# Six-block transformer core on eight Trainium2 cores: residual sums moved into PSUM, a norm applied as a product with a diagonal matrix, and the second attention's keys projected behind the linear attention

## The chip, the cores and the metric

The program runs on the 8 cores of one Trainium2 chip. Each core computes 8 of 64 batches (512 tokens of width 128) and the cores do not communicate. The metric is the device time in microseconds of the slowest core. TensorE (PE), VectorE (DVE), ScalarE (ACT), GpSimd (POOL) and SyncE (SP) each run their own instruction stream, ordered by semaphores.

## The reference

```python
x = x + xattn0(layernorm(x), ctx)                  # cross-attention, 16 heads of 8
x = x + attn0(layernorm(x))                        # the first block that the change touches
x = x + ffn0(layernorm(x))                         # 16 experts, top 2, and a shared expert
x = x + xattn1(layernorm(x), ctx, mask)            # cross-attention with a key mask
x = x + attn1(layernorm(x))                        # self-attention without weights
x = x + ffn1(layernorm(x))                         # 8 experts, top 2, and a shared one, / 3

def attn0(x):                                      # elu features, linear attention
    q, k, v = split(x @ Wqkv + bqkv)
    a = (phi(q) @ (phi(k).T @ v)) / (phi(q) @ sum(phi(k)) + 1e-6)
    x = layer_norm(x + a, g1, b1)
    f = (silu(x @ Wg + bg) * (x @ Wu + bu)) @ Wd + bd
    return layer_norm(x + f, g2, b2)
```

So behind the feed-forward part of attn0 stand two norms, one right behind the other: the block's own (g2, b2) and, after the residual sum with the outer x, the norm of the next block.

## The kernel before, in words

All activations stay in SBUF. x, xn and x1 hold 4 tiles of 128 tokens by 128 features; xnT is the normed input turned, features by 512 tokens. The order of work on every engine is written out by hand in the function `perceiver` (one block for each engine), and everything below is a place in those five lists.

A norm (`Norm`, numbered 0 to 7) is: VectorE takes statistics of each tile (line 194), aggregates them (185) and adds epsilon (188); POOL raises pairs of tiles to the power -0.5 (210); VectorE applies mean and rstd (218); TensorE transposes into bank67 (228); ScalarE copies it out.

- *Linear attention to FFN 0.* TensorE ends the attention, multiplies the down bias with the identity to spread it (1697), and runs 11 filler products (`keep_busy`, line 135, on a constant tile). ScalarE copies that bias, loads the Silu table (1761), and after norm 2's transposes makes xnT (1787) and the high half Xh (1789) with g1 and b1, for two halves of 256 tokens. VectorE makes the low half Xl (1868). TensorE runs 9 fillers and starts the gate (990) and up (994) products of FFN 0. POOL meanwhile adds the spread bias to b1 (1632), scales xn with g1 into x1 (1636) and adds b1 (1638).
- *FFN 0 to FFN 1.* FFN 0 has 3 blocks and writes its result in natural order (1017) into bank01 and bank23. VectorE adds x1 to it (1829), takes norm 3's statistics, centres and scales by g2 (1876), scales by rstd and adds x, to which POOL had added b2 (1882), takes norm 4's statistics and applies it. TensorE beside this projects the keys (259) and values (269) of the second cross-attention between fillers; ScalarE stores the keys (286), VectorE the values (301). Then come norm 4's transposes, four fillers, the router's logits (842), and the router's chain of small instructions on VectorE and ScalarE (882 to 924), whose result is needed by FFN 1. FFN 1's Silu table is loaded after the router's exponentials.
- *FFN 1 to the second attention.* After its last gate and up products FFN 1 runs two fillers, the last down product (1008 to 1010), the natural products (1017), and adds the turned sum (1058). VectorE adds x (1829), norm 5 follows, ScalarE copies xnT (1558), TensorE projects the queries (369), ScalarE stores them (374). POOL adds the output bias to x once norm 5 is applied (1654), clears three small tiles, and then makes the spread queries of units 1 to 7 (328). Seven of the eight units need one; unit 0's is VectorE's.

The changed part of the main list of TensorE, before:

```python
la.tensor(pe, wait_turned_copy(pe, 1))
pe.matmul(core.bank23[:, 0, 0:P], la_bd.broadcast_to([P, P]), ident[:, :], ...)
core.keep_busy(pe, core.bank45[:, 0, :], 11)
norms[2].tensor(pe, ident, lambda eng: eng.wait_ge(la.x1_ready, T))
core.keep_busy(pe, core.bank45[:, 0, :], 9)
...
ffns[0].tensor(pe, linear_block, ident)
```

## Time and profile before

| what | value |
|---|---|
| three runs | 211.28, 212.58, 213.62 us; median 212.58 |
| profiled execution | 211.21 us; spans of its cores 207.8 to 209.3 us |
| span shown (slowest core) | 209.3 us |
| granted TensorE clock | 1.00 on every core |
| busy: PE, DVE, ACT, POOL | 195.1, 145.1, 113.1, 79.3 us |
| weight loads (PEld) | 129.2 us, beside the products |

Times in the views count from the first instruction of the core. A timeline row merges like instructions: its start, the time busy, how many (x), and in brackets how long the engine had been idle before and what ended that. A float32 product is shown as two passes. A pass is issued before the one ahead of it is through, so the spacing of starts, not the mean duration, is what one costs in a row of many. Fillers count as busy.

### The profile page before, as it was taken

What the parts mean: (1) busy time and instruction counts of PE and PEld (TensorE: products, weight loads), DVE (VectorE), ACT (ScalarE), POOL (GpSimd) and SP (SyncE); (2) the same over time, 40 slices, a digit from 0 to 9 for tenths busy, and PEclk for the clock granted to TensorE, in tenths of its full rate; (3) what the DMA queues carried; (4) which work ended last, traced back from release to release, by engine and by line L of the source; (5) the groups of instructions that cost most, each with busy time, mean ns of one, the idle gap of its engine ahead of it and who ended that gap; (6) DMA issues with size and microseconds to landing.
All of it is one profiled execution on the core that took longest, in us unless ns stands there. A gap on an engine that the chain in (4) does not pass through costs nothing. (4 is left out here: it accounts for less than half of the span.)

```text
span 209.3 us, 4383 instructions; the slowest of 8 cores (207.8 to 209.3 us)
## 1 busy us (share of the span) xinstructions
PE 195.1 (93%) x1647; PEld 129.2 (62%) x1647; DVE 145.1 (69%) x378; ACT 113.1 (54%) x207; POOL 79.3 (38%) x82
## 2 busy tenths in 40 slices
PE   8898999899999989999999999988788989999994
PEld 2465666464585757886546666642454768888863
DVE  1568775757349879878545668496655798888881
ACT  2276778265552194674464876536741756455441
POOL 4397579422403268020289566429802000000000
PEclk9999999999999999999999999999999999999999
DMA  5839955500000000000000250000000000000001
GB/s 116 243 93 271 273 172 145 161 0 3 0 0 0 6 0 0 0 0 0 3 0 0 78 155 2 3 0 3 0 3 3 0 0 2 0 0 3 0 0 50
DMA packets 5300, 9.37 MB, mean 45 GB/s; under 512 B 1184, under 2 KB 2592, under 8 KB 5280
## 3 DMA queue, kind: packets, MB, share of 16 engines
q1 hardware_dynamic: 4992, 9.05, 15.2%
q8 instruction: 13, 0.21, 0.4%
q10 hardware_dynamic: 288, 0.05, 0.1%
q14 instruction: 7, 0.06, 0.1%
HBM read 8.83 MB, written 0.26 MB: 43 GB/s over the span
## 5 line engine op out<-in xcount | busy, mean ns | idle before, releaser
L135 PE MATMUL bank<-busy 128*128 128x512 bf16 x132 | 36.3, 402 | 1.0 <-POOL busy L1597 1.0
L1543 POOL TENSOR_TENSOR moe_l<-raw,moe_h 128x768 fp32r<-128x768 f32 (+1 forms) x15 | 26.3, 1760 | 10.3 <-ACT moe_h L1536 10.1
L1088 ACT ACTIVATE work_a<-bank 128x512 f32<-128x512 f32 (+1 forms) x29 | 17.1, 598 | 23.3 <-PE bank L990 23.3
L210 POOL TENSOR_TENSOR rstd<-ve,power 128x2 f32<-128x2 f32 x16 | 11.2, 710 | 42.7 <-DVE ve L188 42.7
L558 DVE TENSOR_REDUCE mneg<-bank 128x8 bf16<-128x1024 f32 x16 | 19.6, 1225 | 8.9 <-PE bank L396 6.2
L135 PEld LDWEIGHTS bank<-busy 128*128 128x128 bf16 x132 | 13.1, 105 | 14.9 <-issue 5.9
L1138 DVE TENSOR_TENSOR work_a<-work_a,bank 128x512 f32<-128x512 f32 x24 | 16.5, 687 | 7.5 <-PE bank L994 7.2
L418 PE MATMUL bank<-spread,K 64*128 64x256 f32 x128 | 21.0, 408 | 0.0
L1126 DVE TENSOR_TENSOR work_b<-ffn_h,work_b 128x512 fp32r<-128x512 f32 (+1 forms) x27 | 19.5, 721 | 0.5 <-ACT work_b L1082 0.4
L328 POOL TENSOR_TENSOR spread<-Q,masks 128x512 f32<-128x512 f32 (+1 forms) x16 | 17.9, 1153 | 3.1 <-DVE spread L328 3.1
L1082 ACT ACTIVATE work_b<-ffn_h 128x512 fp32r<-128x512 f32 (+1 forms) x27 | 17.0, 629 | 0.6 <-DVE ffn_h L1152 0.5
L1152 DVE TENSOR_TENSOR ffn_h<-work_a,bank 128x512 f32<-128x512 f32 x24 | 16.3, 681 | 0.0
L990 PE MATMUL bank<-Xh,moe_h 128*128 128x512 f32 (+2 forms) x32 | 13.1, 410 | 0.2 <-issue 0.2
L994 PE MATMUL bank<-Xh,moe_h 128*128 128x512 f32 (+2 forms) x32 | 12.7, 396 | 0.0
L994 PE MATMUL bank<-Xl,moe_h 128*128 128x512 f32 (+2 forms) x32 | 12.6, 395 | 0.0
L990 PE MATMUL bank<-Xl,moe_h 128*128 128x512 f32 (+2 forms) x32 | 12.6, 395 | 0.0
L990 PE MATMUL bank<-Xh,moe_l 128*128 128x512 f32 (+2 forms) x32 | 12.6, 395 | 0.0
L994 PE MATMUL bank<-Xh,moe_l 128*128 128x512 f32 (+2 forms) x32 | 12.6, 394 | 0.0
L522 ACT ACTIVATE work_a<-bank,mask_bias 128x1024 f32<-128x1024 f32 x8 | 8.9, 1116 | 6.8 <-PE bank L428 6.8
L1008 PE MATMUL bank<-work_b,moe_h 128*128 128x512 f32 (+1 forms) x27 | 11.2, 415 | 1.4 <-DVE work_b L1126 1.4
L1536 ACT ACTIVATE moe_h<-raw 128x768 fp32r<-128x768 f32 (+1 forms) x15 | 12.1, 816 | 0.0
L418 PEld LDWEIGHTS bank<-spread,K 64*128 64x128 f32 x128 | 10.7, 186 | 1.5 <-issue 0.4
(204 smaller groups left out, 410.3 us busy)
## 6 DMA issues: line engine op xcount, KB each, us to landing
raw<-in_moe_g SPq DMA_DIRECT2D x4, 384.0 KB, 3.5
raw<-in_moe_u SPq DMA_DIRECT2D x4, 384.0 KB, 4.2
raw<-in_moe_d SPq DMA_DIRECT2D x4, 384.0 KB, 3.4
xattn_W<-in_xattn_W SPq DMA_DIRECT2D x2, 320.0 KB, 5.8
rows<-in_rows SPq DMA_DIRECT2D x1, 640.0 KB, 8.1
la_w<-in_la_w SPq DMA_DIRECT2D x1, 533.0 KB, 4.3
ctxT<-in_ctxT SPq DMA_DIRECT2D x2, 256.0 KB, 7.2
raw<-in_moe_g SPq DMA_DIRECT2D x1, 320.0 KB, 6.6
```

The source lines that it names most:

```text
L135: pe.matmul(bank, self.busy[:, :], cols(self.busy[:, :], 1, 4), start=True, stop=True)
L328: eng.tensor_tensor(to, q.unsqueeze(len(q.shape) - 1).broadcast_to(to.shape), mask.unsqueeze(len(q.shape)).broadcast_to(to.shape), ALU.mult)\
L418: op = pe.matmul(self.score_banks(u)[:, v, at:at + HALF], self.kv.K[head_rows(v), u * SK:u * SK + SK], q[:, at:at + HALF], start=half == 0 ...
L558: dve.tensor_reduce(b["mneg"][:, u % 2, :].rearrange("p (a g) -> p a g", a=2)[:, :, 0:PAIRS // 2], c.bank01[:, :, :].rearrange("p a (g k) ...
L990: op = pe.matmul(c.bank01[0:r, f % 2, :], w, xs[:, :], start=start, stop=xs is X.Xl)
L994: op = pe.matmul(c.bank23[0:r, f % 2, :], w, xs[:, :], start=start, stop=xs is X.Xl)
L1082: act.activation(b["Hh"][0:r, f % 2, :], b["h"][0:r, f % 2, :], ACT.Copy).then_inc(self.h_hi, 1)
L1088: act.activation(b["sg"][0:r, f % 2, :], c.bank01[0:r, f % 2, :], ACT.Silu, bias=0.0 if k["bg"] is None else k["bg"]).then_inc(self.sg_rea ...
L1126: dve.tensor_tensor(b["Hl"][0:r, f % 2, :], b["h"][0:r, f % 2, :], f32(b["Hh"][0:r, f % 2, :]), ALU.subtract).then_inc(self.h_lo, 1)
L1138: op = dve.tensor_tensor(to, b["sg"][0:r, i, :], c.bank23[0:r, i, :], ALU.mult)
L1152: dve.tensor_tensor(b["h"][0:r, i, :], b["hm"][0:r, i, :], c.bank45[0:r, 0, :], ALU.mult)\
L1543: pool.tensor_tensor(lo, w, f32(hi), ALU.subtract).then_inc(lo_done, 1)
```

## The change

It sums residuals in PSUM. For FFN 0, TensorE turns xnT back with the identity into bank45 and adds the down bias, ahead of the gate products; the down products then accumulate on top, and norm 3 reads the sum from PSUM. For norm 3's application, ScalarE builds a diagonal matrix of rstd for each tile (the identity scaled), and TensorE multiplies it with the centred tile on top of x, which it has put into bank01 with an identity product. Norm 4 reads that from PSUM; ScalarE copies it to x (`keep`). For FFN 1, identity products of x open the natural accumulation in place of the two fillers; norm 5 reads PSUM, and ScalarE copies to x. POOL's three instructions for x1 are gone; its output bias before the second attention waits for the copies. The keys of the second attention move from behind FFN 0 to behind the linear attention, on TensorE and on ScalarE, where they stand ahead of the Silu table load. The second set of values moves behind norm 4's transposes. The filler counts change at each place. No DMA is added or moved in SP's list; the key products wait there for the load group "mask", which is in the same list as before.

```diff
-            dve.bn_stats(stats[:, t, :], self.src[:, t, :]).then_inc(self.stats_done, 1)
+            dve.bn_stats(stats[:, t, :], self.src(t)).then_inc(self.stats_done, 1)
...
+        begun = self.plus is not None or self.natural_banks is not None
+        if self.plus is not None:
+            pe.wait_ge(self.apart_added, 1)
+            for h in range(2):
+                pe.matmul(self.natural_bank(h)[:, 0:HALF], ident[:, :], self.plus[:, 2 * h:2 * h + 2, :], start=True,
+                          stop=False, skip_group_check=True)
+        elif not begun:
+            c.keep_busy(pe, self.natural_bank(0), 2)
...
+        if self.natural_banks is not None:
+            return self.natural_banks[:, h, :]
...
+        spread_rstd = O
...
+        mid = [core.bank01[:, t // 2, P * (t % 2):P * (t % 2) + P] for t in range(T)]
+        norms = [Norm(core, 0, tile_of(x), xn, 0), Norm(core, 1, tile_of(x), xn, 1), Norm(core, 2, tile_of(x1), xn, 2),
+                 Norm(core, 3, lambda t: ffns[0].natural_tile(t), x1), Norm(core, 4, lambda t: mid[t], xn, 3),
+                 Norm(core, 5, lambda t: ffns[1].natural_tile(t), xn, 4), Norm(core, 6, tile_of(x), xn),
+                 Norm(core, 7, tile_of(x), xn, 5)]
...
-        ffns = [GatedFFN(core, 0, 0, 0, 0, la_blocks, halves[0], natural=f1, fillers=0),
+        ffns = [GatedFFN(core, 0, 0, 0, 0, la_blocks, halves[0], natural=f1,
+                         natural_banks=core.bank45),
                 GatedFFN(core, 1, f1, 0, 0, m0_blocks[M0_BLOCKS:] + m0_blocks[0:M0_BLOCKS], halves[1], combT,
                          routers[0], natural_ready=lambda pe: pe.wait_ge(last_down_ready, 1),
-                         apart=n0 - M0_BLOCKS, apart_to=x)]
+                         plus=x, apart=n0 - M0_BLOCKS, apart_to=x)]
...
-                pool.wait_ge(down_bias_ready, 1)
-                pool.tensor_tensor(b1_all, b1_all, down_bias[:, :], ALU.add).then_inc(x1_scaled, 1)
-
-                pool.wait_ge(norms[2].normed, 3 * T)
-                pool.wait_ge(halves[0].ready, halves[0].count(1))
-                pool.tensor_tensor(x1[:, :, :], xn[:, :, :], cols(g1_all, 1, T), ALU.mult).then_inc(x1_scaled, 1)
-                pool.wait_ge(x1_scaled, 2)
-                pool.tensor_tensor(x1[:, :, :], x1[:, :, :], cols(b1_all, 1, T), ALU.add).then_inc(x1_affine, 1)
...
-                pool.wait_ge(norms[5].normed, 6 * T)
+                pool.wait_ge(x_kept, 4)
...
-                pe.matmul(core.bank23[:, 0, 0:P], la_bd.broadcast_to([P, P]), ident[:, :], start=True, stop=True)\
-                  .then_inc(down_bias_done, 1)
-                core.keep_busy(pe, core.bank45[:, 0, :], 11)
+                loaded(pe, "mask")
+                for k in range(NCK):
+                    kv[1].tensor_keys(pe, k)
+                core.keep_busy(pe, core.bank45[:, 0, :], 4)
                 norms[2].tensor(pe, ident, lambda eng: eng.wait_ge(la.x1_ready, T))
-                core.keep_busy(pe, core.bank45[:, 0, :], 9)
+
+                for t in range(T):
+                    pe.wait_ge(affine, t // 2 + 1)
+                    pe.matmul(ffns[0].natural_tile(t), xnT[:, P * t:P * t + P], ident[:, :], start=t % 2 == 0, stop=False,
+                              skip_group_check=True)
+                for h in range(2):
+                    pe.matmul(ffns[0].natural_half(h), la_bd.broadcast_to([P, P]), cols(ident[:, :], 1, 2), start=False,
+                              stop=False, skip_group_check=True)
+                core.keep_busy(pe, core.bank01[:, 0, :], 1)
                 def linear_block(eng):
                     eng.wait_ge(lo_done, n_la)
-                    eng.wait_ge(down_bias_ready, 1)
+                    eng.wait_ge(kv[1].k_ready, 2 * NCK)
                 ffns[0].tensor(pe, linear_block, ident)
-                loaded(pe, "mask")
-                core.keep_busy(pe, core.bank67[:, 0, :], 6)
-                kv[1].tensor_keys(pe, 0)
+
+                core.keep_busy(pe, core.bank67[:, 0, :], 5)
+                pe.wait_ge(biased, 2)
+                for h in range(2):
+                    pe.matmul(core.bank01[:, h, 0:HALF], ident[:, :], x[:, 2 * h:2 * h + 2, :], start=True, stop=False,
+                              skip_group_check=True)
                 core.keep_busy(pe, core.bank67[:, 0, :], 3)
-                pe.wait_ge(ffn_added, 2)
-                kv[1].tensor_keys(pe, 1)
-                for k in range(NCK):
-                    core.keep_busy(pe, core.bank67[:, 0, :], 3)
-                    kv[1].tensor_values(pe, k)
-                core.keep_busy(pe, core.bank67[:, 0, :], 2)
+                for t in range(T):
+                    pe.wait_ge(norms[3].normed, 3 * T + t + 1)
+                    pe.wait_ge(rstd_spread, t + 1)
+                    pe.matmul(mid[t], spread_rstd[:, t, :], x1[:, t, :], start=False, stop=True, skip_group_check=True)\
+                      .then_inc(mid_done, 1)
+                kv[1].tensor_values(pe, 0)
+                core.keep_busy(pe, core.bank67[:, 0, :], 4)
                 norms[4].tensor(pe, ident, lambda eng: None)
-                core.keep_busy(pe, core.bank01[:, 0, :], 4)
+                kv[1].tensor_values(pe, 1)
                 routers[0].tensor_logits(pe)
                 def first_mixture(eng):
                     eng.wait_ge(selected, 4)
                     eng.wait_ge(lo_done, n_moe0)
                     eng.wait_ge(kv[1].v_stored, 2 * NCK)
-                    eng.wait_ge(kv[1].k_ready, 2 * NCK)
+                    eng.wait_ge(x_kept, 2)
                 ffns[1].tensor(pe, first_mixture, ident)
                 core.keep_busy(pe, core.bank01[:, 0, :], 11)
-                norms[5].tensor(pe, ident, lambda eng: eng.wait_ge(ffn_added, 4))
+                norms[5].tensor(pe, ident, lambda eng: None)
                 for h in range(2):
                     att[1].tensor_queries(pe, xnT, wait_turned_copy(pe, 2), W[1]["Wq"], h)
                 def second_attention(eng):
+                    eng.wait_ge(x_kept, 4)
...
-                act.wait_ge(down_bias_done, 1)
-                act.activation(down_bias[:, :], core.bank23[:, 0, 0:P], ACT.Copy).then_inc(down_bias_ready, 1)
+                for k in range(NCK):
+                    kv[1].scalar_keys(act, k)
                 load_table(ACT.Silu)
                 for h in range(2):
@@ -1790,14 +1814,25 @@
                                    bias=b1).then_inc(halves[0].hi_ready, 1)
                 ffns[0].scalar(act)
                 load_table(ACT.Exp)
-                for k in range(NCK):
-                    kv[1].scalar_keys(act, k)
+
+                def keep(n, h, half):
+
+                    act.wait_ge(norms[n].normed, n * T + 2 * h + 2)
+                    act.activation(x[:, 2 * h:2 * h + 2, :], half, ACT.Copy).then_inc(x_kept, 1)
+                for t in range(T):
+                    act.wait_ge(norms[3].rstd_ready, 3 * T + 2 * (t // 2) + 2)
+                    act.activation(spread_rstd[:, t, :], ident[:, :], ACT.Copy, scale=norms[3].buf["rstd"][:, t:t + 1])\
+                       .then_inc(rstd_spread, 1)
+                keep(4, 0, core.bank01[:, 0, 0:HALF].rearrange("p (t d) -> p t d", d=D))
                 halves_scalar(act, halves[1], norms[4])
+                keep(4, 1, core.bank01[:, 1, 0:HALF].rearrange("p (t d) -> p t d", d=D))
                 routers[0].scalar(act)
                 ffns[1].scalar(act, {6: lambda: kv[1].scalar_rounded(act, 0), 8: lambda: kv[1].scalar_rounded(act, 1)})
                 load_table(ACT.Exp)
+                keep(5, 0, ffns[1].natural_half(0))
                 turned_copy(act, norms[5], 2)
+                keep(5, 1, ffns[1].natural_half(1))
...
-                def ffn_sum(n, to, plus):
-
-                    def wait(t):
-                        if t % 2 == 0:
-                            h = t // 2
-                            at = slice(2 * h, 2 * h + 2)
-                            dve.wait_ge(ffns[n].turned, 2 * n + h + 1)
-                            if ffns[n].out_scale == 1.0:
-                                op = dve.tensor_tensor(to[:, at, :], plus[:, at, :], ffns[n].natural_half(h), ALU.add)
-                            else:
-                                op = dve.scalar_tensor_tensor(out=to[:, at, :], in0=ffns[n].natural_half(h),
-                                                              scalar=ffns[n].out_scale, in1=plus[:, at, :],
-                                                              op0=ALU.mult, op1=ALU.add)
-                            op.then_inc(ffn_added, 1)
-                        dve.wait_ge(ffn_added, 2 * n + t // 2 + 1)
-                    return wait
+                def ffn_sum(n):
+                    return lambda t: dve.wait_ge(ffns[n].turned, 2 * n + t // 2 + 1)
+
+                def last_sum(h):
+                    at = slice(2 * h, 2 * h + 2)
+                    dve.wait_ge(ffns[2].turned, 2 * 2 + h + 1)
...
-                dve.wait_ge(x1_affine, 1)
-                norms[3].vector_statistics(dve, ffn_sum(0, x1, x1))
-
+                norms[3].vector_statistics(dve, ffn_sum(0))
                 for t in range(T):
                     dve.wait_ge(norms[3].aggr_done, 3 * T + t + 1)
-                    dve.scalar_tensor_tensor(out=x1[:, t, :], in0=x1[:, t, :], scalar=norms[3].buf["meanvar"][:, t, 0:1],
-                                             in1=g2_all, op0=ALU.subtract, op1=ALU.mult).then_inc(ln2_scaled, 1)
-                dve.wait_ge(biased, 2)
-                for t in range(T):
-                    dve.wait_ge(ln2_scaled, t + 1)
-                    dve.wait_ge(norms[3].rstd_ready, 3 * T + 2 * (t // 2) + 2)
-                    dve.scalar_tensor_tensor(out=x[:, t, :], in0=x1[:, t, :], scalar=norms[3].buf["rstd"][:, t:t + 1],
-                                             in1=x[:, t, :], op0=ALU.mult, op1=ALU.add)\
-                       .then_inc(norms[3].normed, 1)
-                norms[4].vector_statistics(dve, lambda t: dve.wait_ge(norms[3].normed, 3 * T + t + 1))
+                    dve.scalar_tensor_tensor(out=x1[:, t, :], in0=norms[3].src(t), scalar=norms[3].buf["meanvar"][:, t, 0:1],
+                                             in1=g2_all, op0=ALU.subtract, op1=ALU.mult).then_inc(norms[3].normed, 1)
+                norms[4].vector_statistics(dve, lambda t: dve.wait_ge(mid_done, t // 2 * 2 + 2))
                 norms[4].vector_apply(dve)
                 halves_vector(dve, halves[1], norms[4])
                 for k in range(NCK):
                     kv[1].vector_values(dve, k)
                 routers[0].vector(dve)
                 ffns[1].vector(dve)
-                dve.wait_ge(ffns[1].apart_added, 1)
-                norms[5].vector_statistics(dve, ffn_sum(1, x, x))
+                norms[5].vector_statistics(dve, ffn_sum(1))
```

The final sum of FFN 2 is the same two instructions, now in `last_sum`.

## Rows read from the trace of the kernel before

**Rows 1.** The page's costliest groups: line engine op, tiles, count | busy, mean ns | idle
```profile
L135 PE MATMUL bank<-busy 128*128 128x512 bf16 x132 | 36.3, 402 | 1.0 <-POOL busy L1597 1.0
```

**Rows 2.** Timeline, 49.2 to 55.4: start us, us busy, engine, line, count [idle before]
```profile
49.19 0.49 PE L1697 MATMUL bank<-ident,columns 128*128 128x128 f32 x2
...
50.01 1.28 ACT L1761 ACT_TABLE_LOAD   x1
...
51.31 0.20 ACT L1761 ACTIVATE table_load<-busy 128x1 f32<-128x1 bf16 x1
...
52.78 0.57 ACT L1787 ACTIVATE xnT<-bank,columns 128x256 f32<-128x256 f32 x1 [1.27 <-PE bank L228]
...
53.70 0.57 ACT L1787 ACTIVATE xnT<-bank,columns 128x256 f32<-128x256 f32 x1
...
54.82 0.42 DVE L1868 TENSOR_TENSOR Xl<-xnT,Xh 128x256 fp32r<-128x256 f32 x1 [0.49 <-ACT Xh L1789]
...
55.39 0.47 PE L990 MATMUL bank<-Xh,moe_h 128*128 128x512 f32 x1
```

**Rows 3.** Timeline, from the end of FFN 0 to norm 4
```profile
62.18 0.42 DVE L1829 TENSOR_TENSOR x<-x,bank 128x256 f32<-128x256 f32 x1 [1.52 <-PE bank L1017]
...
62.33 1.46 PE L135 MATMUL bank<-busy 128*128 128x512 bf16 x6
...
63.63 1.02 PE L259 MATMUL bank<-ctxT,xattn_W 128*128 128x512 f32 x2
...
64.29 1.50 POOL L210 TENSOR_TENSOR rstd<-ve,power 128x2 f32<-128x2 f32 x2 [6.25 <-DVE ve L188]
...
64.65 1.13 DVE L1876 SCALAR_TENSOR_TENSOR x<-x,meanvar,rows 128x128 f32<-128x128 f32 x4
...
66.64 1.05 PE L269 MATMUL bank<-xattn_W,ctxT 128*128 128x128 f32 x8
66.75 0.48 DVE L194 BATCH_NORM_STATS2 stats<-x 128x6 f32<-128x128 f32 x2
```

**Rows 4.** Timeline, norm 4 to the router's first copy
```profile
68.66 1.28 DVE L218 TENSOR_SCALAR xn<-x,meanvar,rstd 128x128 f32<-128x128 f32 x4 [0.28 <-POOL rstd L210]
...
69.50 0.83 PE L228 MATMUL bank<-ident,xn 128*128 128x128 f32 x4
...
71.12 1.28 DVE L301 TENSOR_TENSOR V<-bank,rows 128x512 f32<-128x512 f32 x2
...
72.47 0.23 DVE L882 COPY route_L<-bank 128x68 f32<-128x68 f32 x1
```

**Rows 5.** Timeline, from the end of FFN 1 into the second attention
```profile
98.21 0.61 PE L135 MATMUL bank<-busy 128*128 128x512 bf16 x2
...
98.87 0.50 PE L1008 MATMUL bank<-work_b,moe_h 128*128 128x512 f32 x1
...
101.22 0.42 DVE L1829 TENSOR_TENSOR x<-x,bank 128x256 f32<-128x256 f32 x1 [1.81 <-PE bank L1058]
...
106.29 0.48 ACT L374 ACTIVATE Q<-bank,columns 128x256 f32<-128x256 f32 x1
...
107.26 4.13 POOL L328 TENSOR_TENSOR spread<-Q,masks 128x512 f32<-128x512 f32 x4
...
111.01 0.29 PEld L391 LDWEIGHTS bank<-K,Q 64*128 64x128 bf16 x8 [0.16 <-issue]
```

**Rows 6.** Groups of instructions by shape, and one stretch: busy of each engine, granted clock
```profile
L286 ACT ACTIVATE K<-bank,key_bias 128x512 f32<-128x512 f32 x3 | 2.1, 692 | 4.1 <-PE bank L259 4.1
L1101 ACT ACTIVATE OT<-bank,route_e 128x128 f32<-128x128 f32 x4 | 1.1, 378 | 0.0
L1558 ACT ACTIVATE xnT<-bank 128x256 f32<-128x256 f32 x6 | 2.3, 385 | 11.2 <-PE bank L228 11.2
L781 DVE SCALAR_TENSOR_TENSOR x<-bank,la_den,xn 128x128 f32<-128x128 f32 x4 | 1.2, 346 | 0.1
158.00:160.00 2.00, 1.04 (x6) 0.44 (x5) 1.59 (x9) 0.39 (x1) 0.69 (x1) 1.00 0.00 0
```

26 lines of the change are left out of this document (13 added, 13 removed).

## The prediction

> **What bounds the kernel now.** I read the page first. TensorE is busy for most of the span, but the group list shows that a good part of that is the filler product of line 135 [rows 1]: 132 products on a constant tile, issued wherever TensorE waits. So its busy share does not say that it sets the end. The timeline does, stretch by stretch. The edit touches three stretches, and I read each for the instruction that starts last.
>
> *Stretch A, end of the linear attention to the first gate product of FFN 0.* ScalarE finishes its Silu table load at 51.51 and is then idle until the transposes of norm 2 land at 52.78; gates start at 55.39, just after VectorE's second low half ends at 55.24 [rows 2]. ScalarE therefore has 1.27 us of slack before its four copies, and TensorE, running fillers, has slack up to 55.2.
>
> *Stretch B, FFN 0 to the router.* VectorE never rests from 62.18 to about 68.4: add, statistics, centre, scale and add, statistics, then POOL's power and the apply at 68.66 [rows 3, 4]. TensorE's keys, values and fillers lie beside it. Then transposes, halves, value copies, and the router's first copy at 72.47. The router sets the rest: Silu cannot be loaded until its exponentials are through, and the first products that need that result follow the load. So what counts in B is the start of the copy at 72.47, not the gate products beside it.
>
> *Stretch C, end of FFN 1 to the queries of the second attention:* two fillers at 98.21, the down product at 98.87, the sum at 101.22, and the chain of norm 5 to the query copy at 106.29 [rows 5]. Everything outside A, B and C is untouched; the final sum is the same two instructions.
>
> **Stretch A after the change.** The down-bias product goes (it started at 49.19) and two key products take its place. One takes 1.02 us, 0.43 of it per pass until the next can issue [rows 3]. The first ends at 50.21, the second at 51.07. ScalarE copies each to SBUF in 0.69 [rows 6]: 50.25 to 50.94, and 51.11 to 51.80. Only behind them stands the table load: 1.28 plus 0.20 brings it to 53.32, so the first copy of norm 2 starts at 53.34, 0.56 later than 52.78 [rows 2]. The four copies start 0.47 apart, as now, so the second xnT half is ready at 54.28 + 0.57 = 54.85. Then TensorE, which had only fillers here, has new work that waits for that half: two 128-column products (0.26 each, from eight passes in 1.05 [rows 3]) to 55.39, two bias products of 256 columns (two passes of 0.215, so 0.43 each) to 56.25, one filler of 0.21. Gates start at 56.46 instead of 55.39. **A: +1.07.** Two ends: if the tail were hidden, ScalarE's delay alone is left, +0.56; if every pass showed its full 0.28 to 0.59 latency, +1.4. I take the issue times, since the rows show passes streaming. The removed POOL work (g1 scaling and bias) had finished well before 62.18; it gives nothing.
>
> One thing the move of the keys leans on: the trace shows the load starting at 50.01 and the next ScalarE instruction at 51.31, 1.30 later [rows 2]. The page of the Trainium skill "ScalarE: Activation LUTs", section "What ACT_TABLE_LOAD costs", puts a drain of 1.38 us behind each load. The trace does not agree; the rival below says what it would do.
>
> **Stretch B after.** Times are in the frame of the old trace, without A's shift. VectorE's adds (0.42 and 0.38, the first at 62.18) fall away, with the waits around them: statistics read PSUM at 62.18. The second pair needs the second half of FFN 0, whose last four passes are ready half a microsecond later (eight take 1.05), so it starts at 62.67 where it started at 63.54. The rest of the pattern is unchanged, so POOL starts 0.87 earlier, at 63.42 instead of 64.29, and the centring at 63.78 instead of 64.65 [rows 3]. The diagonal copies on ScalarE (0.28 apart, 0.38 long [rows 6]) end at 64.55, 64.83 and, behind POOL's second half, 65.35 and 65.63. TensorE meanwhile: five fillers from 62.42 (0.213 each) to 63.49, two products of x to 64.35, three fillers to 64.99. So the first two diagonal products wait for TensorE, not for their inputs: 64.99 to 65.48, visible at 65.67; the others at 66.16. Statistics of norm 4 start at 65.67 instead of 66.75: **1.08 earlier**. The four scale-and-add instructions of VectorE, 1.1 us, are what pays for it; ScalarE and TensorE now stand in that chain.
>
> The apply starts at 67.58. TensorE has by then run one set of values (1.05) and four fillers to 67.85, so transposes start at 68.0; before, they started at 69.50, half a microsecond behind their input [rows 4]. The copies that keep x (0.39) fit in front of the halves. Now the giving back: after the last transpose (issued near 69.1) stands the second set of values, moved from ahead of norm 4 to ahead of the router, another 1.05, and logits start at 70.2. Before, they followed four fillers at about 71.0. The value copies on VectorE (1.28) end at 71.47, before the logits at 71.63. The router's copy starts at 71.67 instead of 72.47. **B: -0.80.** Ends: -0.3 if the new chain through four engines costs 0.1 more at each of five hand-overs; -1.1 if the second values were hidden.
>
> The apply and the statistics now read PSUM. A VectorE instruction on 128 columns takes 346 ns with a PSUM input (the attention's division) [rows 6], and the four applies from SBUF take 1.28 together, 0.32 each [rows 4]. I cost the move at nothing. The page of the Trainium skill "VectorE: DVE Perf Modes", section "Why PSUM operands drop a tier", says that fp32 from SBUF runs at twice the rate and from PSUM not. By it each apply would grow by some 67 ns (an estimate from the page's rate), and B would be -0.5; the trace does not show so fast an SBUF rate at this size: the two rows differ by 0.03.
>
> **Stretch C after.** Two products of x (0.86) replace two fillers (0.43) ahead of the down product. Begun at 98.21 they end at 99.07, so everything to the sum is 0.15 to 0.20 late. The adds (0.42 and, by the same row, about 0.4) go, so statistics start near 101.4, 0.3 earlier, and the apply 0.4 earlier. Eleven fillers, not shortened, end at 104.3 and hold the first transpose, which leaves 0.2 at the xnT copies. Then ScalarE's second keep copy (0.39) stands between the xnT copies and the query copy: 105.80 to 106.19, query copy 106.21 instead of 106.29 [rows 5]. **C: -0.08**, between -0.4 and +0.3. POOL's output bias now waits for the last keep copy, so its seven spreads start 0.75 later than 107.26; the first is needed at 111.0 by the second set of score products [rows 5]. It costs nothing while that 2 us of cover stands; without it, at most 0.75.
>
> **Sum:** +1.07 - 0.80 - 0.08 = +0.19. The profiled execution took 211.21 (span 209.3 plus 1.9 around it), so 211.4 there. The median of the three runs is 212.58, 1.4 above it, so I forecast 212.8. About 1% (2.1 us) is what a measurement of this kernel can tell from no change.
>
> **Rivals.** (1) *A's added work is absorbed, B pays in full*: -0.9 in all, 211.7. For: ScalarE's slack of 1.27. Against: the keys need 1.5 us of ScalarE and leave it 0.56 short. (2) *B returns nothing*, as the diagonal chain's hand-overs take the place of the four VectorE instructions: +1.0, 213.6; it decides if the first diagonal product ends later than 66.6. Against: TensorE, not an input, is its last wait, with 0.2 in hand. (3) *The clock falls in A*, where 15 fillers go. For half a microsecond twice TensorE waits for xnT. If the granted clock went from 2.4 to 1.2 GHz at 53.5, the 18 gate and up products of FFN 0 (0.232 each, 4.2 us) would take twice that: +4.4 in all, 217. Against: TensorE was busy only 1.04 of 2.0 us at 158 to 160 and the clock stayed at 1.00 [rows 6]; A keeps more. (4) *A wait behind the table load, as long as the load itself (1.28), that the slack of 1.27 has hidden*: then the first copy starts at 54.62, 1.84 late instead of 0.56. A +2.35, sum +1.5, 214.1. The row that starts at 51.31 speaks against it. This is the Trainium skill's rule of the drain ("ScalarE: Activation LUTs", above).
>
> **Chances.** Forecast (sum within -0.6 to +0.9) 0.60; rival 1 0.16; rival 2 0.14; clock 0.04; drain 0.02; 0.04 for what I have not seen. Only the clock, and the scatter of runs of which three spread over 2.3 us, takes the result beyond 1%: faster 0.07, within 1% 0.83, slower 0.10. The range takes rivals 1 and 2 and their scatter: 210.9 to 214.4.
>
> **What would show it.** Right: a table load that starts near 51.8 in A, gates of FFN 0 near 56.5; diagonal products from 66.1 (65.0 plus A's shift) and the router's copy near 72.75; the query copy near 106.5. Wrong: gates of FFN 0 before 56.0 (rival 1), statistics of norm 4 less than 0.6 earlier against the start of norm 3's (rival 2), a granted clock under 1.00 between 50 and 60 (rival 3).

## The result, and the profile after

The changed kernel took 213.45 us (median of 15 runs), the kernel before 211.94 (15 runs on the same chip). In two of the 15, as in some executions of the kernel before and of others, some cores ran at a mean clock under 0.95 and took 217 us or more; the ratios leave such executions out, and the counts of cores below leave such cores out. The median of the other 13 is 213.27. The ratio is 1.0045, interval 1.0026 to 1.0064: **0.95 us slower** (0.55 to 1.36), which is clear of noise and under 1%. The forecast was 212.8 and the sum behind it +0.19, so no noticeable change was right and 0.76 us of the difference was not in the sum.

The profiled execution took 213.5 us. The first view is span and clock of each core:

```profile
core: us from the first to the last instruction, mean granted TensorE clock
core 0: 209.0 us, clock 1.000
core 1: 210.6 us, clock 0.999
core 2: 211.4 us, clock 0.992
...
core 7: 211.7 us, clock 0.992
```

Cores 2 and 7 stand apart by their clock; I come to them below. The work of a core was compared stage by stage, each stage running from one instruction's start to the next one's, with the median over the 8 cores. The instructions are those that the prediction used (for B and C it forecast two stages together):

| stage | before | after | difference | predicted |
|---|---|---|---|---|
| A: last state copy to first xnT copy | 4.40 | 4.94 | +0.54 | +0.56 |
| A: to the first gate product of FFN 0 | 2.60 | 2.96 | +0.36 | +0.51 |
| first gate product to first natural product | 4.26 | 4.37 | +0.11 | 0 |
| B: to the first statistics of norm 3 | 2.99 | 2.50 | -0.49 | with the next row |
| B: to the first statistics of norm 4 | 4.11 | 3.48 | -0.63 | -1.08 for both |
| B: to the first transpose of norm 4 | 2.75 | 2.40 | -0.35 | -0.42 |
| B: to the router's first copy | 2.97 | 3.47 | +0.50 | +0.70 |
| C: router's copy to the first statistics of norm 5 | 29.21 | 28.83 | -0.38 | with the next row |
| C: to the first query copy | 4.61 | 4.69 | +0.08 | -0.08 for both |
| query copy to the first statistics of norm 6 | 28.39 | 29.20 | **+0.81** | 0 |
| the rest, to the output | 74.66 | 74.59 | -0.07 | 0 |

A sums to +1.01, B to -0.97, C to -0.30. Together that is -0.26: the three stretches that I worked out are a gain. The loss is in a stretch that I had costed at nothing.

**Stretch A.** Timeline of core 7 (start us, us busy, engine, line, count, idle before); it answers to [rows 2]:

```profile
48.74 0.39 ACT L735 ACTIVATE la_state<-bank 128x258 f32<-128x258 f32 x1 [0.41 <-PE bank L694]
...
49.55 1.98 PE L259 MATMUL bank<-ctxT,xattn_W 128*128 128x512 f32 x4
...
50.72 0.69 ACT L286 ACTIVATE K<-bank,key_bias 128x512 f32<-128x512 f32 x1 [1.59 <-PE bank L259]
...
51.57 0.69 ACT L286 ACTIVATE K<-bank,key_bias 128x512 f32<-128x512 f32 x1 [0.17 <-PE bank L259]
...
52.28 1.28 ACT L1785 ACT_TABLE_LOAD   x1
...
53.68 0.55 ACT L1811 ACTIVATE xnT<-bank,columns 128x256 f32<-128x256 f32 x1
...
54.28 0.71 PE L1715 MATMUL bank<-ident,xnT 128*128 128x128 f32 x4 [0.51 <-ACT xnT L1811]
...
55.19 0.71 PE L1715 MATMUL bank<-ident,xnT 128*128 128x128 f32 x4 [0.20 <-ACT xnT L1811]
...
55.74 1.03 PE L1718 MATMUL bank<-ident,columns 128*128 128x256 f32 x4
56.61 0.38 PE L135 MATMUL bank<-busy 128*128 128x512 bf16 x1
...
56.64 0.59 PE L991 MATMUL bank<-Xh,moe_h 128*128 128x512 f32 x1
```

ScalarE goes without a pause from the second key copy into the table load and from there to xnT: it is the late one. Behind it TensorE is the late one: the second xnT product at 55.19, two bias products, the gates at 56.64. VectorE's second low half ended at 56.12, half a microsecond before. The one filler cost 0.03 ahead of the gates and not 0.21. Another 0.11 comes behind them, in the next stage: from the first gate product to the second it takes 0.42 (56.64 to 57.06) where it took 0.31. That the filler is the reason is my reading; no run has it out.

**Stretch B.** The same core, answering to [rows 3, 4]:

```profile
63.51 0.49 DVE L194 BATCH_NORM_STATS2 stats<-bank 128x6 f32<-128x128 f32 x2 [1.49 <-PE bank L1018]
...
65.45 1.35 ACT L1824 ACTIVATE O<-ident,rstd 128x128 f32<-128x128 f32 x4 [2.73 <-POOL rstd L210]
...
66.28 1.12 PE L1737 MATMUL bank<-x,O 128*128 128x128 f32 x8
...
67.00 0.49 DVE L194 BATCH_NORM_STATS2 stats<-bank 128x6 f32<-128x128 f32 x2 [0.79 <-PE bank L1737]
...
68.93 1.38 DVE L218 TENSOR_SCALAR xn<-bank,meanvar,rstd 128x128 f32<-128x128 f32 x4 [0.27 <-POOL rstd L210]
69.40 1.30 PE L228 MATMUL bank<-ident,xn 128*128 128x128 f32 x4 [0.24 <-DVE xn L218]
...
70.53 1.06 PE L269 MATMUL bank<-xattn_W,ctxT 128*128 128x128 f32 x8
...
71.35 0.26 PE L842 MATMUL bank<-gates_h,Xh 128*128 128x18 f32 x1
...
72.87 0.23 DVE L882 COPY route_L<-bank 128x68 f32<-128x68 f32 x1
```

The statistics take their tiles from the bank, and the diagonal products start 2.77 after them (2.81 forecast). The give-back is there: the second values at 70.53 stand between the transposes and the logits at 71.35. They cost 0.82 there (70.53 to 71.35), which is eight passes by the spacing of their starts. The router's copy is at 72.87.

**The stretch with the loss.** Core 7, from the query product and the query copy of the second attention on:

```profile
107.21 1.34 PE L369 MATMUL bank<-xnT,xattn_W 128*128 128x256 f32 x4
...
107.95 0.48 ACT L374 ACTIVATE Q<-bank,columns 128x256 f32<-128x256 f32 x1
108.14 1.27 POOL L1664 TENSOR_TENSOR x<-x,rows 128x512 f32<-128x512 f32 x1 [1.92 <-ACT x L1821]
...
108.46 1.50 DVE L328 TENSOR_TENSOR spread<-Q,masks 128x512 f32<-128x512 f32 x1 [1.48 <-ACT Q L374]
...
109.99 0.63 ACT L510 ACTIVATE Q<-spread 128x512 bf16<-128x512 f32 x1 [0.94 <-DVE spread L328]
...
110.88 0.40 PE L391 MATMUL bank<-K,Q 64*128 64x128 bf16 x8 [1.04 <-ACT Q L510]
```

and the same instructions in the kernel before (core 1), which the rows of the prediction left out:

```profile
105.44 1.27 POOL L1654 TENSOR_TENSOR x<-x,rows 128x512 f32<-128x512 f32 x1 [0.72 <-DVE xn L218]
106.79 0.69 DVE L328 TENSOR_TENSOR spread<-Q,masks 128x512 f32<-128x512 f32 x1 [1.43 <-ACT Q L374]
...
107.52 0.63 ACT L510 ACTIVATE Q<-spread 128x512 bf16<-128x512 f32 x1
...
108.40 0.40 PE L391 MATMUL bank<-K,Q 64*128 64x128 bf16 x8 [0.18 <-issue]
```

VectorE's spread of unit 0 takes 1.50 us where it took 0.69, on every one of the eight cores to 0.01. It is the same instruction on the same shape. What differs is POOL: its output bias ended at 106.71 before, 0.08 ahead of the spread, and now it runs beside the spread, because it waits for the last keep copy. ScalarE's copy waits 0.94 for the spread, TensorE 1.04 for ScalarE. 1.50 less 0.69 is 0.81, the whole loss of the stage.

**The clock.** Windows of core 2 (busy us and count of PE, PEld, DVE, ACT, POOL, then the granted clock) at the end of A:

```profile
52.00:56.00 4.00, 3.03 (x14) 2.23 (x15) 1.74 (x6) 3.15 (x6) 0.32 (x1) 0.92 0.00 0
...
56.00:58.00 2.00, 2.00 (x6) 1.34 (x6) 0.00 (x0) 0.00 (x0) 0.00 (x0) 0.50 0.00 0
```

and of core 7 at the end of B:

```profile
68.00:72.00 4.00, 3.75 (x25) 2.47 (x24) 3.28 (x12) 1.43 (x4) 1.34 (x2) 1.00 0.02 6
...
74.00:76.00 2.00, 2.00 (x6) 1.57 (x5) 1.68 (x16) 1.86 (x4) 0.43 (x1) 0.50 0.00 0
```

On each the clock fell once from 2.4 to 1.2 GHz (granted 1.00, then 0.50) and came back. On core 2 the stage from the first xnT copy to the gates took 3.78 instead of 2.96 and the gate and up stage of FFN 0 5.18 instead of 4.37, 1.63 in all; on core 7 the stage from the router's copy to the first down product took 7.45 instead of 5.79, 1.66 more. The other six cores did not fall, doing the same work. Over all runs 27 of 116 cores of the changed kernel show a mean clock of 0.995 or less (I call such a core fallen), with a median span of 211.2, against 209.5 for the others. Of the kernel before, in the runs beside the experiments, it was 11 of 438, four of them at 0.96 to 0.97. The slowest core is the time: 10 of the 13 executions had at least one fallen core, and in 8 it was the slowest.

So there are two candidates for what the sum lacked: the spread, and a fall on about one core in four.

### The profile page after: what moved, and what is told of

It is laid out like the page before. It is cut to its first block and busy times, and to the rows that moved or that the text cites. A ratio compares the mean times of both kernels' runs of the same rounds, so it can differ in the third digit from the quotient of the medians.

```text
span 211.7 us, 4374 instructions; the slowest of 8 cores (209.0 to 211.7 us)
## 1 busy us (share of the span) xinstructions
PE 195.1 (92%) x1647; PEld 131.8 (62%) x1647; DVE 143.3 (68%) x370; ACT 115.1 (54%) x214; POOL 75.8 (36%) x79
## 5 line engine op out<-in xcount | busy, mean ns | idle before, releaser
L135 PE MATMUL bank<-busy 128*128 128x512 bf16 x106 | 29.4, 401 | 1.0 <-POOL busy L1614 1.0
L135 PEld LDWEIGHTS bank<-busy 128*128 128x128 bf16 x106 | 10.3, 104 | 11.7 <-issue 4.2
L991 PE MATMUL bank<-Xh,moe_h 128*128 128x512 f32 (+2 forms) x32 | 13.7, 428 | 0.1
L991 PE MATMUL bank<-Xh,moe_l 128*128 128x512 f32 (+2 forms) x32 | 13.1, 408 | 0.0
L995 PE MATMUL bank<-Xh,moe_h 128*128 128x512 f32 (+2 forms) x32 | 12.9, 403 | 0.0
L995 PE MATMUL bank<-Xl,moe_h 128*128 128x512 f32 (+2 forms) x32 | 12.9, 403 | 0.0
L991 PE MATMUL bank<-Xl,moe_h 128*128 128x512 f32 (+2 forms) x32 | 12.9, 403 | 0.0
L995 PE MATMUL bank<-Xh,moe_l 128*128 128x512 f32 (+2 forms) x32 | 12.9, 402 | 0.0
```

The costliest lines, as they stand in the source:

```text
L135: pe.matmul(bank, self.busy[:, :], cols(self.busy[:, :], 1, 4), start=True, stop=True)
L991: op = pe.matmul(c.bank01[0:r, f % 2, :], w, xs[:, :], start=start, stop=xs is X.Xl)
L995: op = pe.matmul(c.bank23[0:r, f % 2, :], w, xs[:, :], start=start, stop=xs is X.Xl)
```

## The experiments

The theory for the +0.81: VectorE's spread and POOL's bias add, each with two inputs in SBUF, hold each other up, so the bias must not run beside the spread. Rival: the seven spreads of POOL, which start later, are late. The theory for the falls: TensorE's waits in A bring them. Rival: they come from elsewhere, or are chance.

### POOL's bias behind its seven spreads

```diff
                 norms[5].gpsimd(pool)
-                pool.wait_ge(x_kept, 4)
-                pool.tensor_tensor(x, x, bo[1], ALU.add)
...
+                att[1].spread.wait(pool, 0)
                 att[1].gpsimd(pool, after_second_unit)    # the bias add now in its callback for unit 0
```

> The changed kernel with POOL's output-bias add moved behind its seven spreads, and the spreads made to wait for VectorE's. In the changed kernel VectorE's spread of unit 0 takes 1.50 us where it took 0.69, while the bias add runs beside it. Theory 'shared access': two instructions that each read two SBUF tensors on VectorE and POOL do not run side by side, so the spread takes 0.69 again and the second attention is 0.8 us shorter than in the changed kernel; ratio to the kernel before 1.000 to 1.002 instead of 1.0045. Rival 'late spreads': it is POOL's own spreads, 1.0 us later after the query copy, that cost; then some 0.7 comes back here too, but VectorE's spread stays at 1.5. Rival 'clock alone': the attention stays 0.8 longer, ratio 1.0045.

The ratio was 1.0025 (0.9989 to 1.006), the stage from query copy to norm 6's statistics 28.39, to the hundredth that of before. The spread takes 0.69 again, and TensorE waits 0.24 for ScalarE's copy where it waited 1.04:

```profile
106.18 0.69 DVE L328 TENSOR_TENSOR spread<-Q,masks 128x512 f32<-128x512 f32 x1 [1.48 <-ACT Q L374]
...
107.80 0.40 PE L391 MATMUL bank<-K,Q 64*128 64x128 bf16 x8 [0.24 <-ACT Q L510]
```

The +0.81 belongs to the bias add's place. POOL's spreads start earlier here too, so this run alone does not put the rival aside; the next one does. Of its cores 11 of 48 still fell.

### POOL's bias waits for VectorE's spread, its own spreads stay behind it

```diff
                 pool.wait_ge(x_kept, 4)
+                att[1].spread.wait(pool, 0)
                 pool.tensor_tensor(x, x, bo[1], ALU.add)
```

> The changed kernel in which POOL's output-bias add only waits for VectorE's spread of unit 0 to be done; its own spreads then start about 3.1 us after the query copy instead of 2.0. Theory 'shared access': VectorE's spread takes 0.69, the first copy of it starts 1.2 after the query copy, POOL's first spread is ready at 4.2, just before it is needed at 4.7; the second attention is 0.7 us shorter than in the changed kernel. Rival 'late spreads': it is 1.1 us longer than in the changed kernel.

```profile
105.99 0.69 DVE L328 TENSOR_TENSOR spread<-Q,masks 128x512 f32<-128x512 f32 x1 [1.48 <-ACT Q L374]
...
106.83 1.27 POOL L1665 TENSOR_TENSOR x<-x,rows 128x512 f32<-128x512 f32 x1 [3.08 <-DVE spread L328]
...
107.60 0.40 PE L391 MATMUL bank<-K,Q 64*128 64x128 bf16 x8 [0.24 <-ACT Q L510]
...
108.64 2.04 POOL L328 TENSOR_TENSOR spread<-Q,masks 128x512 f32<-128x512 f32 x2
```

This is the clean test of the two, since here POOL's spreads start later than in the changed kernel, 2.65 behind VectorE's instead of 1.50. The stage took 28.52, 0.13 over before and 0.68 under the changed kernel. Late spreads are worth 0.13 at most; the rival falls. (The ratio, 1.0048, 0.9997 to 1.0098, is too wide to say more. 8 of 48 cores fell.)

### The kernel before, with its bias add pushed beside the spread

```diff
                 pool.wait_ge(norms[5].normed, 6 * T)
+                pool.wait_ge(xnT_ready, 6)
                 pool.tensor_tensor(x, x, bo[1], ALU.add)
```

> The kernel before with one wait added: POOL's output-bias add waits for both xnT copies of norm 5 (it starts some 0.8 us later, and runs beside VectorE's spread of unit 0). Nothing of the change is in it. Theory 'shared access': VectorE's spread takes 1.2 to 1.5 us instead of 0.69 and the second attention is 0.5 to 0.8 us longer; ratio 1.002 to 1.004. Rival: something else of the change (x read by PSUM copies, statistics from PSUM) makes the spread slow; then it stays at 0.69 here and the ratio at 1.000.

```profile
106.57 1.26 POOL L1655 TENSOR_TENSOR x<-x,rows 128x512 f32<-128x512 f32 x1 [1.59 <-ACT xnT L1558]
107.05 1.34 DVE L328 TENSOR_TENSOR spread<-Q,masks 128x512 f32<-128x512 f32 x1 [1.43 <-ACT Q L374]
```

One wait, no part of the change, and the cost is there: the spread takes 1.34, the stage 29.04 instead of 28.39 (+0.65). The ratio was 1.0024 (0.9996 to 1.0053); 0.65 us is 1.0031. The two rows also size it. Here the spread starts 0.48 behind POOL's start and ends 0.56 behind POOL's end; in the changed kernel it starts 0.32 behind and ends 0.55 behind POOL's end. Both last until POOL is through and 0.55 or 0.56 longer, 0.14 less than a whole spread takes alone. POOL's add is not slowed: it takes 1.26 here, 1.27 in the changed kernel and 1.27 in the kernel before. The Trainium skill states a rule for this ("SBUF — State Buffer", section "Who interferes with whom"): a VectorE instruction with two SBUF inputs contends with a GpSimd instruction that reads SBUF, since its second input comes through the read interface that they share, and the order of issue decides which of the two is held up. The trace agrees: POOL's add was first in both, and 1.50 and 1.34 follow from its end.

### The table load first, and the bias products first

```diff
-                for k in range(NCK):
-                    kv[1].scalar_keys(act, k)
                 load_table(ACT.Silu)
+                for k in range(NCK):
+                    kv[1].scalar_keys(act, k)
...
-                for t in range(T):
-                    ... xnT product t ...
-                for h in range(2):
-                    ... bias product h ...
+                for h in range(2):
+                    ... bias product h (start=True) ...
+                    ... xnT products 2h, 2h + 1 (start=False) ...
```

> The changed kernel with two orders changed in stretch A: ScalarE loads the Silu table before it stores the keys (it then fits ahead of the keys' products), and TensorE issues the bias products ahead of the xnT products of their half, in time in which it waited. If my account of A holds (0.56 us from ScalarE, 0.5 from TensorE's tail), the time from the last state copy to the first gate product falls from 7.90 to 7.0 or 7.1, and the ratio to the kernel before is about 1.001 instead of 1.0045. If the added products themselves cost (rival), it stays at 7.4 or more.

```profile
48.31 0.39 ACT L735 ACTIVATE la_state<-bank 128x258 f32<-128x258 f32 x1 [0.41 <-PE bank L694]
...
48.72 1.28 ACT L1785 ACT_TABLE_LOAD   x1
...
52.71 0.56 ACT L1811 ACTIVATE xnT<-bank,columns 128x256 f32<-128x256 f32 x1 [0.88 <-PE bank L228]
...
54.50 0.61 PE L1718 MATMUL bank<-ident,xnT 128*128 128x128 f32 x4
...
55.31 0.47 PE L991 MATMUL bank<-Xh,moe_h 128*128 128x512 f32 x1
```

State copy to gates: 7.00, as before the change. The load fills the time in which ScalarE waited 1.59 for the keys, and xnT again waits for TensorE (0.88). All of A's cost goes, with all of A's new work still done, and the gate stage is at 4.26 again. The ratio was 0.9964 (0.9929 to 0.9999), with the bias add still in its bad place; I had expected about 1.001. Against the changed kernel that is 0.0081, or 1.7 us, where the stages hold 0.9 and the 0.11 behind them. None of 42 cores fell, which may be the rest; two ratios from different jobs, with these intervals, can't show it.

### The table load first, alone

The first hunk of the edit above alone.

> The changed kernel with the Silu table loaded before the keys are stored, and nothing else. By my account of stretch A this gives back ScalarE's 0.56 and leaves TensorE's tail: from the last state copy to the first gate product 7.4 us instead of 7.90 (7.0 with both orders changed). If the tail is hidden, 7.0. Theory 'clock in A': with TensorE waiting less, cores at a mean clock of 0.992 get rarer than 1 in 4; rival: they stay at 1 in 4.

State copy to gates 7.37: the first xnT copy is back where it was (4.40 behind the state copy), and from there to the gates it takes 2.97 where it took 2.60. So A splits into 0.53 on ScalarE and 0.37 on TensorE, as the prediction had it. The ratio was 1.0008 (0.9977 to 1.0039). 6 of 96 cores fell. With xnT earlier, one of TensorE's two waits for it (0.51) is gone, and the other (0.20) is left.

### Three fillers in A where TensorE waits for xnT

```diff
+                core.keep_busy(pe, core.bank01[:, 0, :], 2)
                 for t in range(T):
+                    if t == 2:
+                        core.keep_busy(pe, core.bank01[:, 0, :], 1)
```

> The changed kernel with three fillers put back where TensorE waits for xnT in stretch A (two ahead of the first half's products, one ahead of the second's). In the changed kernel a core in four or five shows a mean granted clock of 0.992 in a run and is 1.5 us longer. Theory 'clock in A': the fall to 1.2 GHz follows the thinner work in A, and the cores at 0.992 become about half as frequent or rarer, with the median 0.3 to 0.8 us lower. Rival: the falls follow the end of stretch B (transposes, values, logits without fillers); then they are as frequent as before. Stretch A's own length stays within 0.1 us.

The window that shows what the fillers do, on core 4, beside the 3.03 of core 2 above:

```profile
52.00:56.00 4.00, 3.83 (x21) 2.43 (x21) 1.41 (x4) 2.75 (x6) 0.00 (x0) 1.00 0.00 0
```

In this run all eight cores are at 3.83 or more in that window. In the changed kernel the six that did not fall are at 3.00 to 3.30 there, on both sides of core 2's 3.03, so the busy time does not tell which core falls. Every stage kept its length, and the ratio was 1.0036 (0.9996 to 1.0076). 2 of 48 cores fell, where 19 of 96 did in the two runs of the same job that leave A as it is (11 and 8 of 48, above) and 27 of 116 in the changed kernel. Only TensorE's waits were changed. So most of the falls come from those in A. The profiled executions of these three kernels agree: of their five fallen cores four fell in A and one, core 7 above, at the end of B. A fall costs about 1.7 us on the core that it hits. What the falls cost in the time can't be read from the overlapping intervals of this run and the changed kernel.

### The three edits together

Table load first, bias products first, POOL's bias late.

> The changed kernel with the three orders of the earlier runs together: table ahead of keys, bias products ahead of the xnT products, POOL's output bias behind its spreads. If the three costs are the whole account, what is left is the gain of B (0.97) and of C (0.3): 1.2 to 1.4 us faster than the kernel before, ratio 0.994, no core at 0.992. Rival 'unnamed cost': ratio 0.997 or more.

**0.9933 (0.9902 to 0.9965)**; 4 of 100 cores fell; the median span of the others is 207.7, against 209.1 for the kernel before in the same job. It beats both kernels. The stages are those of the table with A at 7.00, the gates' stage at 4.26 and the attention at 28.39. What is left is -0.97, -0.30 and -0.07: -1.34 us, or 0.9937. Only the expectation that no core would fall was wrong.

### And the second values ahead of norm 4's transposes

B's give-back of 0.50 looks like something to win too: with both sets of values in the time in which TensorE ran four fillers, the logits follow the transposes.

```diff
-                kv[1].tensor_values(pe, 0)
-                core.keep_busy(pe, core.bank67[:, 0, :], 4)
+                for k in range(NCK):
+                    kv[1].tensor_values(pe, k)
                 norms[4].tensor(pe, ident, lambda eng: None)
-                kv[1].tensor_values(pe, 1)
+                core.keep_busy(pe, core.bank23[:, 0, :], 3)
                 routers[0].tensor_logits(pe)
```

> As the run with the three orders, and the second set of values issued ahead of norm 4's transposes in place of four fillers, with three fillers behind the transposes. If the values ahead of the logits cost what I put there (0.5 to 0.7 given back), the time from the first transpose to the router's copy falls from 3.47 to about 3.0 while the time before it grows by at most 0.2: 0.3 to 0.5 us below the other run, ratio 0.992. Rival: VectorE's halves and value copies set the router's copy; then no more than 0.1.

From the first transpose to the router's copy it took 3.29 instead of 3.47: 0.18 won, where I had expected 0.5. The cores without a fall were 0.4 shorter in their median (207.3; the stages hold 0.18 of it), and the time was no better all the same: the ratio was 0.9964 (0.9934 to 0.9995), whose interval overlaps that of the three edits, and the median 211.24 against 210.73. 27 of 96 cores fell, against 4 of 100 in the same job, and all four that the profile caught fell at the end of B. Windows of core 7, one of them:

```profile
68.00:72.00 4.00, 3.48 (x20) 2.60 (x21) 3.55 (x13) 1.64 (x5) 0.27 (x1) 0.91 0.01 4
72.00:76.00 4.00, 4.00 (x13) 3.08 (x13) 2.85 (x22) 2.79 (x5) 1.91 (x1) 0.66 0.02 4
```

What the shorter core won, the more frequent fall took back.

### The same with fillers between

```diff
                 for k in range(NCK):
                     kv[1].tensor_values(pe, k)
+                    core.keep_busy(pe, core.bank23[:, 0, :], 1)
                 norms[4].tensor(pe, ident, lambda eng: None)
-                core.keep_busy(pe, core.bank23[:, 0, :], 3)
+                core.keep_busy(pe, core.bank23[:, 0, :], 4)
```

> As the run with the second set of values ahead of norm 4's transposes, with three more fillers: one behind each set of values, four instead of three behind the transposes. In that run 27 of 96 cores stood at a mean clock of 0.992 and the falls began at the end of stretch B. Theory 'clock in B': with the fillers back the falls drop to the 1 in 20 or so of the kernel before; undisturbed cores are 0.1 to 0.3 us longer than there (207.3), the median of the runs near or below the run with the three orders. Rival: the falls come from the order of the values itself and stay at 1 in 4.

This run has no ratio, as it had no execution of the kernel before to set beside it. Of the 24 cores that count none fell. I ran it again:

> The kernel of the experiment before (table load first in stretch A, bias products first, POOL's bias add behind its spreads, both sets of values ahead of norm 4's transposes with one filler behind each set and four behind the transposes), run again because nearly all its executions were disturbed. Theory 'an idle TensorE behind the router's stretch makes the clock fall, fillers hold it': the undisturbed cores keep a span near 207.3, few of them (under 5 in 100) fall, and the ratio to the kernel before comes to about 0.991 to 0.993, that is 0.3 to 0.4 us under the kernel with only three edits. Rival 'the order itself brings the fall, the fillers don't matter': one core in four falls as without the fillers, and the ratio stays near 0.996.

0.9949 (0.993 to 0.9969), 209.96 us. 2 of 56 cores fell, against 27 of 96 with fewer fillers. The rival, that the order brings the falls whatever the fillers, is out. The expected further gain over the three edits (0.991 to 0.993) was not seen, and the stages say why: the fillers gave back 0.15 of the 0.18 that the order had won (transposes 0.05 later, then 3.39 to the router's copy). The spans agree. The others' median of 207.3 is 1.3 under the kernel before on this chip (208.6); with the three edits it was 1.4 (207.7 and 209.1).

### ScalarE's last keep copy behind the query copies

> As the run with the three orders, with ScalarE's last copy that keeps x moved behind the two query copies (TensorE's fillers then come before its wait for that copy). If the keep copy stood in the way of the query copy, as I put it for stretch C, the time from norm 5's first statistics to the query copy falls from 4.69 to 4.3 or 4.4 and all cores are 0.3 us shorter than with the three orders; ratio to the kernel before 0.992. Rival: the query products set it; then no change.

The edit is the one below, on top of the three edits. This run has no ratio either. Run again on top of the kernel with fillers:

```diff
-                keep(5, 1, ffns[1].natural_half(1))
                 for h in range(2):
                     att[1].scalar_queries(act, bq[1], h)
+                keep(5, 1, ffns[1].natural_half(1))
...
-                    eng.wait_ge(x_kept, 4)
                     core.keep_busy(eng, core.bank01[:, 0, :], 6)
+                    eng.wait_ge(x_kept, 4)
```

> The same with ScalarE's last copy of the second natural half put behind its two query copies, and TensorE's six fillers ahead of the wait for that copy. Theory 'the query copies of the second attention stand behind a copy that nothing needs before them': the stretch from norm 5's first statistics to the query copy shrinks by about 0.3 us (from 4.7 to 4.4), the ratio by 0.0015. Rival 'the spread of VectorE in front of the score products sets that point': the query copy is earlier, the first score products are not, and the time stays that of the kernel beside it.

```profile
104.07 1.34 PE L369 MATMUL bank<-xnT,xattn_W 128*128 128x256 f32 x4
...
104.78 0.47 ACT L374 ACTIVATE Q<-bank,columns 128x256 f32<-128x256 f32 x1
```

The query copy starts 0.71 behind its product; with the keep copy ahead of it, 0.74 (107.21 to 107.95 in the changed kernel). So the keep copy fits into the time in which ScalarE waits for the product. Of the expected 0.3 us there are 0.03, and the next stage gives that back (28.46 instead of 28.40). The ratio, 0.9938 (0.9913 to 0.9962), can't be told from that of the kernel beside it, 0.9949. The expectation was wrong: I had taken the keep copy for the last wait because it stands last in the list.

## The prediction, step by step

**A: right.** ScalarE +0.54 (0.56 predicted), TensorE's tail +0.36 (0.51), and +0.11 behind the first gate product, where I had none. Together 1.01 against 1.07. Moving the load took away the first term, moving the bias products the second. Rival 1 (A absorbed) is out: the gates came 0.90 late. Rival 4 too: xnT started 1.40 behind the load's start (52.28 to 53.68), which leaves no room for a second wait of 1.28.

**B: right in its mechanism, mis-sized in two terms.** Statistics of norm 4 came 1.12 earlier (1.08). I had the second values at 1.05, which was the busy time; by the start of the next instruction they cost 0.82, and the give-back was 0.50 instead of 0.70. I had taken the spacing of the passes in A and not here. The second term is the PSUM apply, which I cost at nothing by two rows that differ by 0.03 [rows 4, 6]; it is the smaller of the two. The groups by shape of the changed kernel set the two sources side by side (count, then busy and mean ns of one):

```profile
L218 DVE TENSOR_SCALAR xn<-x,meanvar,rstd 128x128 f32<-128x128 f32 x20 | 6.0, 343 | 1.8 <-POOL rstd L210 1.7
L218 DVE TENSOR_SCALAR xn<-bank,meanvar,rstd 128x128 f32<-128x128 f32 x8 | 2.8, 406 | 0.6 <-POOL rstd L210 0.6
```

The same operation takes 343 ns from SBUF and 406 from PSUM. The rule of the Trainium skill ("VectorE: DVE Perf Modes", section "Why PSUM operands drop a tier") gave an estimate of 67 ns; the trace agrees, with 63. What it does to the stage is less than I had worked out from it: the four applies take 1.38 together instead of 1.28, and only the first of them stands ahead of the first transpose (2.40 behind the statistics, 2.33 predicted). The -0.5 that I gave for B by that rule charged all four to the path; B came to -0.97. I had also compared unlike things: the duration of the attention's division from PSUM with the spacing of the applies from SBUF (1.28 for four). Rival 2 (B returns nothing) is out.

**C: right in sign, too small.** The statistics of norm 5 came 0.38 earlier, where I had 0.3, and the query copy 0.30 instead of 0.08. The step that missed is that the second keep copy would stand between xnT and the query copy: it fits in the time in which ScalarE waits for the query product, as the last experiment shows.

**The step that failed** is "POOL's output bias now waits for the last keep copy, so its seven spreads start 0.75 later ... It costs nothing while that 2 us of cover stands". The half on the spreads holds: even later ones cost 0.13 at most. What I did not ask was what the moved instruction runs beside in its new place. It had ended 0.08 before VectorE's spread, the one spread on the path, and now ran through it: +0.81, and three kernels that move only its place confirm it. I had rows of POOL's spreads [rows 5], but not the rows of the bias add and of VectorE's spread.

**The clock (rival 3)** was the right mechanism with the wrong shape. I had it as a choice for the whole kernel, 4.4 us at a chance of 0.04. It is a fall on about one core in four, about 1.7 us each, since the clock comes back within the stage. The sign that I had named for it, a granted clock under 1.00 between 50 and 60, was there on core 2. TensorE's two waits for xnT, which I had at half a microsecond each, are 0.51 and 0.20; core 7 fell at the end of B, which I had not named. My evidence against it (TensorE busy only 1.04 of 2.0 us at 158 to 160, and the clock stayed) was one window on one core; with eight cores and the slowest counting, a fall that misses three cores in four still hits most runs.

**The sum of the stages** is +1.01 - 0.97 - 0.30 + 0.81 - 0.07 = +0.48 on every core; the runs showed +0.95. For the falls an estimate comes out of the runs. Taking 1.65 us off each fallen core of the 13 executions (the two that were profiled lost 1.63 and 1.66) lowers their mean time by 0.74, from 213.01 to 212.27. Together with the stages that is 1.2, inside the measured interval of 0.55 to 1.36. The three executions without a fall took 211.67, 212.28 and 212.64. So the spread and the falls are enough for what my sum lacked, but the share of the falls is an estimate. The run that took most of them away, with three fillers in A, came to 1.0036, and its interval is too wide to tell 0.2 us from 0.7. Each core's time also takes in where it starts: the state copy that opens A came between 47.5 and 49.6 us after the first instruction on the eight cores (46.8 to 48.4 before), so the slowest core is slowest partly before the change begins.

**Luck.** The total came nearer than its parts, twice over. A, B and C together were better than I had them by 0.45, which hid more than half of the spread's 0.81. And the 212.8 was counted from the median of three runs, 212.58, which lies 0.64 above the median of fifteen, 211.94; from there the sum would have given 212.1.

## What to carry to other kernels

When an instruction moves, list what the other engines run in its new place, not only who waits for it: here a POOL add with cover enough stretched a VectorE instruction from 0.69 to 1.50 us. A table load belongs where ScalarE waits anyway, and constant addends ahead of the products whose inputs are late; these two reorderings gave back all that the new work had cost. On eight cores, count falls of the clock over all cores and runs: a kernel whose other cores were 0.4 us shorter came out no faster, with 27 of 96 cores fallen instead of 4 of 100.

## What the runs showed of the hardware that I had not expected

- A VectorE product and a POOL add, each with two SBUF operands, did not run side by side: a spread of 0.69 us that began 0.32 or 0.48 behind POOL's add ended 0.55 or 0.56 behind its end (1.50 and 1.34 us), while POOL's add kept its 1.27.
- With the same instructions in the same order, 27 of 116 cores had a fall of the clock and the others had none. Three fillers in TensorE's waits made it 2 of 48.
- A filler just ahead of float32 products showed 0.03 us at its place; the first of these products to the second then took 0.11 more than before.
